# Issue order of the probability-times-values matmuls over the column tiles of TensorE

### What does this kernel compute?

```python
def attention(x, qkv_w, qkv_b, proj_w, proj_b):          # x: [8, 512, 128]
    q, k, v = (x @ qkv_w.T + qkv_b).reshape(B, N, 3, 16, 8).transpose(2, 0, 3, 1, 4)
    attn = einsum('bhnd,bhmd->bhnm', q, k) * 8 ** -0.5 + alibi
    attn = where((abs(rel) >= 32) | (rel > 0), -inf, attn)
    out = einsum('bhnm,bhmd->bhnd', softmax(attn), v)    # the matmuls that are reordered
    return out.transpose(0, 2, 1, 3).reshape(B, N, C) @ proj_w.T + proj_b

def ffn(x):                                              # 16 experts, 64 wide, top 2 by sigmoid
    hg, hu = x @ experts_wg, x @ experts_wu              # all experts are computed
    return x + shared_mlp(x) + sum_of_top2(gates * ((silu(hg) * hu) @ experts_wd))

x = layernorm(x + attention(x)); x = layernorm(x + ffn(x))
```

### Which lines change?

The loops over the blocks, the groups and the two kinds of matmul change places. Before, the own and the previous matmul of one block and group followed each other, and all groups of a block came before the next block, so eight matmuls in a row went to the same column tile. After, the block `s` is the innermost loop: four own matmuls go to the four column tiles in turn, then four previous ones, then the next group. The matmuls, their operands and their number are the same, and so are the waits ahead of the step and the signal behind it. No other step and no other engine's order is touched.

```diff
-                        for s in range(SBT):
-                            b_ = SBT * t + s
-                            for g in range(G):
-                                dst = pv[W * s:W * (s + 1), HG * g:HG * (g + 1), :].rearrange("p h d -> p (h d)")
-                                last = pe.matmul(dst, p_own[:, t % 2, g, s, :],
-                                                 vbd[:, b_, g].rearrange("p h d -> p (h d)"),
-                                                 start=True, stop=(b_ == 0), tile_position=(0, W * s))
-                                if b_ > 0:
-                                    last = pe.matmul(dst, p_prev[:, t % 2, g, s, :],
-                                                     vbd[:, b_ - 1, g].rearrange("p h d -> p (h d)"),
-                                                     start=False, stop=True, tile_position=(0, W * s))
+
+                        for g in range(G):
+                            for own in (True, False):
+                                for s in range(SBT):
+                                    b_ = SBT * t + s
+                                    dst = pv[W * s:W * (s + 1), HG * g:HG * (g + 1), :].rearrange("p h d -> p (h d)")
+                                    if own:
+                                        last = pe.matmul(dst, p_own[:, t % 2, g, s, :],
+                                                         vbd[:, b_, g].rearrange("p h d -> p (h d)"),
+                                                         start=True, stop=(b_ == 0), tile_position=(0, W * s))
+                                    elif b_ > 0:
+                                        last = pe.matmul(dst, p_prev[:, t % 2, g, s, :],
+                                                         vbd[:, b_ - 1, g].rearrange("p h d -> p (h d)"),
+                                                         start=False, stop=True, tile_position=(0, W * s))
                         last.then_inc(pv_mm, 1)
```

### What did one profiled run look like?

How to read it: one execution, slowest core, us unless ns; L and a number is a source line. 1 busy time by engine, 2 the same in 40 slices (tenths; PEclk the granted TensorE clock), 3 DMA queues, 4 the chain that set the end, 5 groups by cost and what they waited for, 6 DMA issues and landing times.

```text
span 479.9 us, 13505 instructions
## 1 busy us (share of the span) xinstructions
PE 343.9 (72%) x5352; PEld 268.7 (56%) x5352; DVE 316.9 (66%) x700; ACT 179.0 (37%) x380; POOL 233.7 (49%) x187
## 2 busy tenths in 40 slices
PE   4113563998399777998499949985798767985883
PEld 1003452577267664777377737774576646773572
DVE  0203533985679684987589767978498759776672
ACT  3603224442436153444344353525262533331231
POOL 3303821465627661576436652757158623463082
PEclk9565585899789995999699978998699959997998
DMA  6681175077702982097606870398109720800350
GB/s 194 207 168 34 62 184 111 1 159 204 168 5 59 243 177 75 3 211 198 138 0 142 228 180 0 83 238 172 56 10 255 157 63 5 177 5 20 76 120 27
DMA packets 32029, 55.34 MB, mean 115 GB/s; under 512 B 2880, under 2 KB 20096, under 8 KB 30848
## 3 DMA queue, kind: packets, MB, share of 16 engines
q1 hardware_dynamic: 32000, 54.93, 47.5%
HBM read 44.17 MB, written 10.75 MB: 114 GB/s over the span
## 4 chain that ended last, share of the span: by engine, by line
DMA 39%; DVE 19%; PE 15%; issue 10%; POOL 9%; SPq 5%; ACT 3%; DVEq 0%; POOLq 0%; ACTq 0%
DMA k_stack<-k_parts 25%; DMA k_parts<-parts 14%; PE pd L740 5%; POOL parts L429 4%; SPq L350 3%; DVE ga L617 3%; DVE pt L649 2%; POOL sf L414 2%; DVE sf L639 2%; SPq L335 2%; PE sc L796 2%; POOL p_prev L421 1%; DVE mx L643 1%; DVE y L688 1%; PE m L708 1%
## 5 line engine op out<-in xcount | busy, mean ns | idle before, releaser
L434 POOL TENSOR_TENSOR hid<-hid,gate_rows 128x512 f32<-128x512 f32 x64 | 80.7, 1274 | 48.6 <-DMA gate_rows<-gates_scratch 34.9
L468 ACT ACTIVATE th<-pg 128x512 f32<-128x512 f32 (+1 forms) x72 | 42.9, 596 | 129.2 <-PE pg L710 129.2
L815 PE MATMUL bank<-vbd,p_own 128*32 128x36 f32 x1024 | 62.0, 206 | 26.6 <-POOL p_prev L421 18.1
L414 POOL TENSOR_TENSOR sf<-sf,mx 128x512 f32<-128x512 f32 x32 | 33.5, 1047 | 95.2 <-DVE mx L643 95.2
L815 PEld LDWEIGHTS bank<-vbd,p_own 128*32 128x32 f32 x1024 | 58.2, 116 | 35.5 <-issue 35.4
L421 POOL TENSOR_TENSOR p_prev<-pt,alibi_prev 128x512 f32<-128x512 f32 x32 | 56.2, 1756 | 41.4 <-DVE pt L649 41.4
L740 PEld LDWEIGHTS pd<-wd,hid 128*128 128x128 f32 x512 | 69.2, 207 | 8.9 <-issue 4.3
L740 PE MATMUL pd<-wd,hid 128*128 128x128 f32 x512 | 71.0, 291 | 1.2 <-POOL hid L434 1.2
L819 PE MATMUL bank<-vbd,p_prev 128*32 128x36 f32 x960 | 60.4, 203 | 0.0
L624 DVE SCALAR_TENSOR_TENSOR hid<-ga,pu 128x512 f32<-128x512 f32 (+1 forms) x72 | 49.1, 682 | 15.1 <-PE pu L710 14.1
L819 PEld LDWEIGHTS bank<-vbd,p_prev 128*32 128x32 f32 x960 | 57.1, 117 | 0.0
(11 more groups left out here) (97 smaller groups left out, 643.3 us busy)
## 6 DMA issues: line engine op xcount, KB each, us to landing
gate_rows<-gates_scratch SPq DMA_DIRECT2D x32, 512.0 KB, 8.1
q_stack<-q_parts SPq DMA_DIRECT2D x24, 384.0 KB
k_stack<-k_parts SPq DMA_DIRECT2D x24, 384.0 KB
q_parts<-parts SPq DMA_DIRECT2D x8, 384.0 KB, 8.7
k_parts<-parts SPq DMA_DIRECT2D x8, 384.0 KB, 9.1
xtin<-in_xt SPq DMA_DIRECT2D x8, 256.0 KB, 9.2
xtv<-in_xt SPq DMA_DIRECT2D x8, 256.0 KB, 9.0
xin<-in_x SPq DMA_DIRECT2D x8, 256.0 KB, 9.5
```

The lines of the kernel that those rows point to most:

```text
L414: pool.tensor_tensor(flat, flat, mx[:, t % 2, :].rearrange("p (a w) -> p a w", w=1) .broadcast_to([128, G * SBT, W]), ALU.subtract).then_i ...
L434: pool.tensor_tensor(hid[:, j, :], hid[:, j, :], gate_rows[:, j - 1, :], ALU.mult).then_inc(gated, 1)
L468: act.activation(th[0:rows, j % 2, :], pg[0:rows, :], ACT.Tanh, scale=0.5).then_inc(tanh_out, 1)
L815: last = pe.matmul(dst, p_own[:, t % 2, g, s, :], vbd[:, b_, g].rearrange("p h d -> p (h d)"), start=True, stop=(b_ == 0), tile_position=( ...
```

### How fast was the old version?

| | before |
|---|---|
| median of 3 executions | 481.76 us (481.12 to 483.01) |
| profiled execution, first to last instruction | 479.9 us |
| mean granted TensorE clock, share of full speed | 0.861 |
| TensorE matmul busy | 343.9 us (72%) |
| TensorE weight load busy | 268.7 us (56%) |
| VectorE busy | 316.9 us (66%) |
| GpSimd busy | 233.7 us (49%) |
| ScalarE busy | 179.0 us (37%) |
| chain that ended last, by engine | DMA 39%, DVE 19%, PE 15%, issue 10%, POOL 9%, SPq 5%, ACT 3% |
| DMA `k_stack<-k_parts` on that chain | 25% |
| DMA `k_parts<-parts` on that chain | 14% |

### What happened to the run time?

Run time went up by 1.8%.

| | before | after |
|---|---|---|
| median time | 481.44 us (480.88 to 483.01, 4 runs) | 490.18 us (488.67 to 494.85, 4 runs) |
| ratio, 95% interval | | 1.0183 (1.0128 to 1.0238) |
| profiled execution, span | 479.9 us | 486.9 us |
| mean granted TensorE clock | 0.861 | 0.839 |
| TensorE matmul busy | 343.9 us | 319.5 us |

What follows compares the result with a forecast made beforehand. The trip of q and k through DRAM was taken to bound the middle turns. Savings of 1.6 us (first batch), 1.0 and perhaps 0.3 (last), 0 to 0.2 (middle) were put at 3.0, giving 478.8 us, range 475.8 to 481.8.

Steps and rivals of the forecast that it cites:

- off the path in the middle turns: Middle turns: the trip of q and k through DRAM sets the end, probability matmuls are off it; saving 0 to 0.2 us.
- a step shrinks from 2.0 us to about 1.0: Probability matmuls: 64 at 31 ns, 2.0 us a step, fall to 13 to 18 ns each, so about 1.0 us goes.
- 1.6 us are saved in the first batch's attention and 1.0 to 1.3 in the last: On the path: about 1.6 us off the first batch's step; 1.0 off the last piece, perhaps 0.3 off those before.
- the 3.5 that was given as the upper end: Whole kernel: upper end of the summed saving, given as 2.6 to 3.5 us.
- the forecast sum: Whole kernel: savings in the first batch, last batch and middle turns, 2.6 to 3.5 us, say 3.0.
- The way to the other side that was named: Behind the stack wait: less activity leaves the clock low longer; 0.7 us lost in seven turns, 483.7 us; slower: chance 0.08.

### Why was the prediction wrong?

**The main cause.** Issuing the matmuls over the column tiles made the first piece of each batch's attention about 1 us shorter (TensorE was busy with it for 0.73 us instead of 1.68 in a middle turn). TensorE's next step, ScalarE's copy of the first parts of q and k (L498), and GpSimd's 2.2 us subtraction of them (L426) moved forward with it. Before, the subtraction started just behind the last two products of VectorE's router; now it starts 0.3 us ahead of the first of them (L602). That product reads two inputs from SBUF and is held until GpSimd's instruction is over: 1.94 us instead of 0.20, in each of the six middle turns (from the scores of the second batch to those of the last, 79.81 to 389.23 us in the kernel before). The product is on the chain that leads to the next trip of q and k through DRAM. With that one subtraction kept back until the router was done, and the new matmul order kept, the kernel took 479.52 us, against 490.18 for the change as it was and about 482 for the kernel before. With one input of the product in PSUM, and the subtraction as early as after the change, it took 479.7 us.

**That the reordered step is off the path in the middle turns, and these give 0 to 0.2 us: wrong, and this is the step that failed.** The forecast took a step that no wait of the chain names as having no effect on it. Its end sets when ScalarE and GpSimd start, and GpSimd's start decides whether VectorE, which is on the chain, is held. The six turns took 8.75 us more, 318.17 against 309.42. Against the same kernel with the subtraction kept back (307.31) they took 10.86 us more; six holds of 1.74 us make 10.4.

The two figures are close in part by luck. Each turn has a stretch of work, from its first scores to the start of GpSimd's last part of q and k (L429), and then the trip to the next scores. Summed over the six turns of each profiled execution (us):

| kernel | work | trip | both |
|---|---|---|---|
| before | 128.32 | 181.10 | 309.42 |
| after the change | 141.41 | 176.76 | 318.17 |
| changed, the subtraction kept back | 129.06 | 178.25 | 307.31 |
| changed, one input of the products in PSUM | 128.68 | 179.39 | 308.07 |

After the change the work took 12.35 us more than with the subtraction kept back, 1.9 beyond the holds themselves, and the trips took 1.49 less. Why the trips differ is not shown. Without the collision the work is no shorter than before, so that the faster step saves nothing there was right.

**That a step shrinks from 2.0 us to about 1.0: right in kind, undersized.** The last piece went from 1.93 to 0.76 us, 12 ns for each of its 64 matmuls as the profile counts them (two for each of the step's 32 float32 matmuls), below the 13 to 18 ns that were estimated. The Trainium skill has a measurement of the same effect ("TensorE: Matmul & The Clock Gate", "Why this matters for your kernels"): 2.38 times for three column tiles with 512 columns. The 2.5 times here, with four tiles and 36 columns in float32, goes the same way.

**That 1.6 us are saved in the first batch's attention and 1.0 to 1.3 in the last: about right.** The first piece of the first batch went from 2.9 us (45.55 to 48.46) to 1.2 (46.32 to 47.56). From the first scores of that attention to the start of the last part it took 15.5 us instead of 17.0, but the next scores started only 0.45 us earlier, as the attention itself had begun 0.8 us later and the trip behind it took 0.2 more. Behind the last trip 1.3 us were saved. The savings that were forecast, 1.6, 1.3 and 0.2 us, add up to at most 3.1 and not to the 3.5 that was given as the upper end. With the subtraction kept back the change is worth 0.5% (ratio 0.9951, interval 0.9918 to 0.9983), which is 2.4 us of 482.38, where 3.0 were forecast. That these are close does not show the forecast sum right term by term: of the 4.4 us by which the profiled execution of that kernel is shorter than that of the kernel before, 2.1 lie in the middle turns, in trips that took less time and not in the step.

**The way to the other side that was named, a clock that stays low for longer behind the trip: not the cause.** It was priced at 4.9 us over seven turns. With the new order and no collision, the six stretches of work took 129.06 and 128.68 us, at most 0.7 more than the 128.32 before. The profiled execution of the kernel with the subtraction kept back has a mean granted clock of 0.840, the change as it was 0.839, and their median times are 10.7 us apart. Where only the pieces 1 to 3 had the new order, three quarters of the saved work, the time was 481.54 us; with piece 0 alone, one quarter, it was 491.92. With the old matmul order and more work on TensorE, but the collision made by an exchange of two of its steps, it was 493.65. The clock does fall after the change, to 0.63 in the stretch from 203 to 207.5 us, a mean of its two levels of 1.2 and 2.4 GHz, but behind the 1.96 us for which TensorE waits for the held router. With the same short matmuls and no hold it stays at 1.00 there (196 to 203.5 us, with the subtraction kept back and with one input in PSUM alike): this fall is a consequence. Its own share was not measured; the 1.9 us that the work took beyond the holds leave it no more room than that.

**What the profile of before already showed.** VectorE's sum of 128 x 4 numbers (L599) a little ahead of the product took 0.98 us, with the neighbours of sixteen times its size at 0.21. It ended when GpSimd's L414, a subtraction in the softmax that had begun 0.09 us earlier, was done:

```profile
196.74 0.21 DVE L598 TENSOR_TENSOR rt<-rt,rs 128x64 f32<-128x64 f32 x1
...
196.99 0.98 DVE L599 TENSOR_TENSOR rs<-rs 128x4 f32<-128x4 f32 x1
...
196.90 1.05 POOL L414 TENSOR_TENSOR sf<-sf,mx 128x512 f32<-128x512 f32 x1 [2.76 <-DVE mx L643]
```

And the 2.1 us subtraction began 0.03 us behind the router's last product. Together these rows hinted that if the subtraction came half a microsecond earlier, the product could be held for 1.7 us a turn.

The Trainium skill states the rule ("SBUF — State Buffer", "Who interferes with whom"): an instruction of VectorE with two inputs in SBUF contends with one of GpSimd that reads SBUF, and whoever comes first keeps the other waiting until its instruction is done. The traces agree for VectorE: 1.94 us with both inputs in SBUF, 0.21 us with one in PSUM beside the same subtraction, and 0.21 us for the router's sum of two inputs in SBUF (L600), which started 0.02 us ahead of that subtraction. That GpSimd is kept waiting in turn they hardly show: its subtraction took 2.18 us behind that sum and 2.13 without it.

### What carries over to other kernels?

Before an engine is made faster, look at what its earlier end sets off on the others, and whether a long GpSimd instruction then lands just ahead of a short VectorE instruction with two inputs in SBUF on the chain. The profile counted the held instruction as busy, with no wait beside it, so look for one that takes far longer than its size would lead you to expect, and see whether its end lies at the end of a GpSimd instruction. The remedies that worked were a wait that keeps the long GpSimd instruction behind the short chain (479.52 us) and one input in PSUM (479.7 us); cutting the GpSimd instruction in two did not help (490.06 us).

### What did the runs show of the hardware?

- A product of VectorE with both inputs in SBUF was held until the GpSimd instruction that was running was done: 1.94 us for a product that takes 0.20, and 0.97 and 1.07 us where GpSimd's 2.2 us of work came as two instructions. The first of the two products ended 0.09 us behind GpSimd's first half, and the next product met the second half.
- The same product with one input in PSUM took 0.21 us in the middle of the same GpSimd instruction, and a reciprocal of VectorE, which has one input, took its usual 0.18 us beside it.
- Float32 matmuls of 32 x 36 results that went to the four column tiles in turn followed each other at 12 ns (0.76 us for 64, as the profile counts them), and with eight of the program's matmuls in a row in one tile at 30 ns (1.93 us for 64), both with the clock granted in full (2.4 GHz). At a granted clock of 0.50 the 56 of a first piece took 1.2 us instead of 2.9.
- The granted clock fell to 0.63 over 4.5 us (203 to 207.5) behind 2 us in which TensorE was busy for 0.28; where the wait was 0.23 us it stayed at 1.00.
